# Cross-attention loop of a decoder block: a new order of its items, values and query masks through ScalarE, and the routing of the batch before the last inside the last loop

### Which function is being tuned?

```python
# cross-attention, 16 heads of 8 columns
qh = (q @ Wq.T + bq); kh = (k @ Wk.T + bk); vh = (v @ Wv.T + bv)      # split into heads
scores = jnp.einsum('bhqd,bhkd->bhqk', qh, kh) / np.sqrt(D_K)
scores = jnp.where(mask, scores, -1000000000.0)
weights = jax.nn.softmax(scores, axis=-1)
out = jnp.einsum('bhqk,bhkd->bhqd', weights, vh)
return out @ Wo.T + bo                                                # heads joined again
# experts
logits = -dist2 + jnp.einsum('bld,ed->ble', x, rw) + rb               # dist2: to 16 keys
topv, topi = jax.lax.top_k(logits, TOP_K)                             # TOP_K = 4
w = jax.nn.softmax(topv, axis=-1)
hidden = jax.nn.gelu(jnp.einsum('bld,efd->blef', x, w1) + b1, approximate=False)
exp_out = jnp.einsum('blef,edf->bled', hidden, w2) + b2
sel = jnp.take_along_axis(exp_out, topi[..., None], axis=2)
fused = jnp.sum(w[..., None] * sel, axis=2)
```

### Which lines change?

- The items of the loop stand in another order. `turn0` of a batch comes in that batch's own loop (half step 15) instead of the next one's, `n3`, `lg`, `turn1`, `tr`, `proj` come earlier, and `chosen`, `weigh`, `stats`, the inverse root and `refine` move with them.
- The last batch's loop has a list of its own (`T_LAST`). It takes the batch before the last through all of its routing, with `normal_rows` on VectorE; the counts get an item of their own, `pl`. The tail keeps the last batch alone.
- From batch 2 on, ScalarE copies the values half of `kv0` and `kv1` out of the bank, without the bias, and GpSimd adds the bias as it writes `VX`. ScalarE also makes the query masks from batch 2 on.
- At the start of the expert stage VectorE does `stage_low(0)` ahead of `x_low(0)`.

```diff
--- before.py
+++ after.py
@@ -359,16 +359,18 @@
         T_NEXT = ((("kv0", 1), "e2"), (("kv1", 1), "e3"), (("k0", 1), "e2"), (("k1", 1), "e3"), (("s0", 0), "e2"),
                   (("nx", 3), "e3"), (("k2", 1), "e2"), (("pq", 3), "e3"), (("q0", 1), "e2"), (("ks", 0), "e3"))
         T_NEXT_AT = (2, 3, 7, 8, 9, 11, 12, 13, 14, 14)
-        T_LOOP = (("s1", 0, 0), ("k3", 1, 1), ("n3", -2, 2), ("turn0", -1, 3), ("lg", -2, 4), ("q1", 1, 5),
-                  ("kv0", 2, 6), ("turn1", -1, 7), ("kv1", 2, 8), ("tr", -1, 9), ("s0", 1, 10), ("proj", -1, 11),
-                  ("k0", 2, 12), ("k1", 2, 13), ("q0", 2, 14), ("k2", 2, 15))
-        T_TAIL = (("turn0", B - 1), ("n3", B - 2), ("lg", B - 2), ("turn1", B - 1), ("tr", B - 1), ("proj", B - 1),
-                  ("n3", B - 1), ("lg", B - 1), ("tr", B))
-        DVE_KINDS = ("kv0", "kv1", "turn0", "turn1", "lg", "tr", "proj", "ks", "pq")
+        T_LOOP = (("s1", 0, 0), ("n3", -2, 1), ("lg", -2, 2), ("k3", 1, 3), ("turn1", -1, 4), ("q1", 1, 5),
+                  ("kv0", 2, 6), ("kv1", 2, 7), ("tr", -1, 8), ("s0", 1, 9), ("proj", -1, 10), ("k0", 2, 11),
+                  ("k1", 2, 12), ("q0", 2, 13), ("k2", 2, 14), ("turn0", 0, 15))
+        T_LAST = (("s1", 0, 0), ("n3", -2, 1), ("lg", -2, 2), ("turn1", -1, 4), ("tr", -1, 5), ("proj", -1, 7),
+                  ("n3", -1, 11), ("lg", -1, 12), ("pl", -1, 14), ("turn0", 0, 15))
+        T_TAIL = (("turn1", B - 1), ("tr", B - 1), ("proj", B - 1), ("n3", B - 1), ("lg", B - 1), ("pl", B - 1))
+        DVE_KINDS = ("turn0", "turn1", "lg", "tr", "proj", "pl", "ks", "pq")
+        STATS_AT, ROOT_AT, REFINE_AT = (11,) * (B - 1) + (7,), (12,) * (B - 1) + (8,), (13,) * (B - 1) + (9,)
         DVE_ITEMS = (("k0", 0), ("k1", 0), ("k2", 0), ("k3", 0), ("nx", 0), ("nx", 1), ("nx", 2))
 
         def on_vector(x):
-            return x[0] in DVE_KINDS or x in DVE_ITEMS
+            return x[0] in DVE_KINDS or x in DVE_ITEMS or (x[0] in ("kv0", "kv1") and x[1] < 2)
 
         def pair(hs):
 
@@ -385,7 +387,7 @@
 
         def t_loop(b):
 
-            return [((n, b + d), hs) for n, d, hs in T_LOOP if 0 <= b + d < B]
+            return [((n, b + d), hs) for n, d, hs in (T_LOOP if b < B - 1 else T_LAST) if 0 <= b + d < B]
 
         T_ORDER = (list(T_FIRST) + list(T_NEXT) + [(x, "t") for b in range(B) for x, _ in t_loop(b)]
                    + [(x, "t") for x in T_TAIL])
@@ -573,7 +575,8 @@
 
                 wait(g, pv_done, R * G * (c - 1))
                 g.wait_ge(*t_emptied("kv1", c))
-                g.tensor_copy(VX[:, c % 2, :, :, 0:8], heads(VST[:, :, :])).then_inc(vx_rdy, 1)
+                g.tensor_tensor(VX[:, c % 2, :, :, 0:8], heads(VST[:, :, :]),
+                                heads(bkv_x[:, D:2 * D].unsqueeze(1).broadcast_to([P, TM, D])), ALU.add).then_inc(vx_rdy, 1)
 
             def q_features(c, half):
 
@@ -688,7 +691,7 @@
                 if b >= 2:
                     send_ready(b - 2)
                     send(b - 2, 0)
-                if b:
+                if 0 < b < B - 1:
                     normal_rows(g, b - 1)
             send(B - 3, 1)
             for c in (B - 2, B - 1):
@@ -785,7 +788,13 @@
 
                 src = t_bank(n, c)
                 act.wait_ge(t_full, T_AT[n, c] + 1)
-                if n == "nx":
+                if n in ("kv0", "kv1"):
+                    j = int(n[2])
+                    act.wait_ge(k_rdy, 2 * c + j + 1)
+                    if j == 0:
+                        act.wait_ge(vx_rdy, c)
+                    ins = act.copy(VST[:, 2 * j:2 * j + 2, :], src.rearrange("p (t c) -> p t c", c=2 * D)[:, :, D:2 * D])
+                elif n == "nx":
                     ins = act.copy(xnTx[:, 512 * c:512 * c + 512], src)
                 elif n == "n3":
                     ins = act.copy(XT3[:, :], src[:, 0:TN * P])
@@ -819,6 +828,12 @@
                 if c >= 2:
                     act.wait_ge(e_full, 2 * HS * (c - 1))
                 act.activation(MBT[:, c % 2], MT8[:, c % 2], ACT.Copy, bias=-BIG, scale=BIG).then_inc(mbt_rdy, 1)
+
+            def mask_q_next(c):
+
+                act.wait_ge(m_in[c % 2], 16 * (c // 2 + 1))
+                act.wait_ge(mx_rdy, 2 * H * (c - 1))
+                act.activation(MB[:, c % 2], M8[:, c % 2], ACT.Copy, bias=-BIG, scale=BIG).then_inc(mb_rdy, 1)
 
             def inverse_root(c):
 
@@ -894,18 +909,18 @@
                         out_copy_x(b, 0)
                     if b + 1 < B and hs == 2:
                         mask_k(b + 1)
-                    if b >= 2 and hs == 6:
+                    if b >= 2 and hs == 4:
                         pick_weights(b - 2)
-                    if b and hs == 13:
+                    if b + 2 < B and hs == 8:
+                        mask_q_next(b + 2)
+                    if b == B - 1 and hs == 13:
+                        pick_weights(B - 2)
+                    if b and hs == ROOT_AT[b]:
                         inverse_root(b - 1)
                     for (n, c), at in here:
                         if at == hs and not on_vector((n, c)):
                             t_copy(n, c)
-            t_copy("n3", B - 2)
             out_copy_x(B - 1, 1)
-            pick_weights(B - 2)
-
-
             inverse_root(B - 1)
             t_copy("n3", B - 1)
             pick_weights(B - 1)
@@ -1110,11 +1125,11 @@
                     for tt in range(TN):
                         ins = pe.matmul(dst[:, tt * E:(tt + 1) * E], XT3[:, tt * P:(tt + 1) * P], kw[:, :],
                                         start=True, stop=True)
-                elif n == "tr":
-                    for tt in range(TN) if c < B else ():
+                elif n in ("tr", "pl"):
+                    for tt in range(TN) if n == "tr" else ():
                         ins = pe.transpose(bps[:, tt * P:(tt + 1) * P], On[:, tt, :], ident[:, :])
-                    if c:
-                        pe.wait_ge(pick_rdy, c)
+                    if n == "pl" or 1 <= c <= B - 2:
+                        pe.wait_ge(pick_rdy, c + (n == "pl"))
                         pe.matmul(bps[:, N:N + E], tri_bf[:, :], PK[:, 0, :], start=True, stop=True)
                         pe.matmul(bps[:, N + E:N + 2 * E], tri_bf[:, :], PK[:, 1, :], start=True, stop=False)
                         pe.matmul(bps[:, N + E:N + 2 * E], ones_bf[:, :], PK[:, 0, :], start=False, stop=True)
@@ -1309,7 +1324,7 @@
 
             pe.wait_ge(mx_rdy, 2 * H * B)
             pe.wait_ge(e_rdy, HS * B)
-            pe.wait_ge(*t_emptied("tr", B))
+            pe.wait_ge(*t_emptied("pl", B - 1))
             pe.wait_ge(map_rdy, 1)
             rows_turn(0)
             rows_turn(1)
@@ -1445,12 +1460,13 @@
                 dve.wait_ge(t_full, T_AT[name, c] + 1)
                 if n == 0:
                     wait(dve, kf_rdy, c * 3)
-                    wait(dve, vx_rdy, c)
+                    if c < 2:
+                        wait(dve, vx_rdy, c)
                 src = t_bank(name, c).rearrange("p (t c) -> p t c", c=2 * D)
                 dve.tensor_tensor(KV[:, 2 * n:2 * n + 2, :], src[:, :, 0:D],
                                   bkv_x[:, 0:D].unsqueeze(1).broadcast_to([P, 2, D]), ALU.add).then_inc(k_rdy, 1)
-                dve.tensor_tensor(VST[:, 2 * n:2 * n + 2, :], src[:, :, D:2 * D],
-                                  bkv_x[:, D:2 * D].unsqueeze(1).broadcast_to([P, 2, D]), ALU.add).then_inc(t_dve, 1)
+                if c < 2:
+                    dve.tensor_copy(VST[:, 2 * n:2 * n + 2, :], src[:, :, D:2 * D]).then_inc(t_dve, 1)
 
             def mask_q(c):
                 dve.wait_ge(m_in[c % 2], 16 * (c // 2 + 1))
@@ -1556,7 +1572,7 @@
 
             def tile_map():
 
-                dve.wait_ge(*t_emptied("tr", B))
+                dve.wait_ge(*t_emptied("pl", B - 1))
                 rch.step(dve.tensor_tensor(LOW[:], iota_f[:, :].unsqueeze(2).broadcast_to([P, E, E]),
                                            iota_f[:, :].unsqueeze(1).broadcast_to([P, E, E]), ALU.is_ge))
                 rch.link(dve.tensor_tensor(CNT[:, :], NEXT[:, :], first_f[:, :], ALU.subtract))
@@ -1587,12 +1603,13 @@
                     dve.tensor_tensor(On[:, :, 64 * q:64 * q + 64].rearrange("p t (h d) -> p t h d", d=HD), o[:, :, :, 0:8],
                                       rq.unsqueeze(3).broadcast_to([P, TN, H // 2, HD]), ALU.mult).then_inc(t_dve, 1)
                 elif n == "tr":
-                    if b < B:
-                        i = dve.tensor_copy(OnT[:, :], bps[:, 0:N])
-                        if b == 0:
-                            i.then_inc(t_dve, 1)
-                    if b:
+                    i = dve.tensor_copy(OnT[:, :], bps[:, 0:N])
+                    if not 1 <= b <= B - 2:
+                        i.then_inc(t_dve, 1)
+                    if 1 <= b <= B - 2:
                         place(b - 1)
+                elif n == "pl":
+                    place(b)
                 else:
                     xb = X[:, bass.ts(b, TN), :]
```

(32 more changed lines are left out.)

### What did one profiled run look like?

One profiled execution on the slowest core, in us unless ns is written; L12 is line 12 of the kernel. 1 busy time (PEld: TensorE's weight loads), 2 busy tenths in 40 slices (PEclk: granted clock), 3 DMA queues, 4 the chain that ended last, 5 costly groups with the idle time before them and its releaser, 6 DMA issues.

```text
span 913.0 us, 16635 instructions
## 1 busy us (share of the span) xinstructions
PE 712.6 (78%) x5443; PEld 473.9 (52%) x5484; DVE 678.3 (74%) x1656; ACT 578.6 (63%) x768; POOL 473.0 (52%) x566
## 2 busy tenths in 40 slices
PE   3346668778778775968999999999992499999970
PEld 2134436456455443633444444444441499999970
DVE  4769999999999997685778898888636255555544
ACT  2526889899899849124767657657651367777740
POOL 2226777686776957130212644645446266566660
PEclk9755555555555555655999999999995699999995
DMA  9970000000000200009020111000005122222218
GB/s 297 335 220 0 1 1 1 1 1 1 1 1 1 70 1 0 1 3 276 19 66 13 33 33 31 16 17 19 19 18 183 50 70 82 75 78 81 84 53 230
DMA packets 63011, 56.62 MB, mean 62 GB/s; under 512 B 9712, under 2 KB 57200, under 8 KB 62800
## 3 DMA queue, kind: packets, MB, share of 16 engines
q1 hardware_dynamic: 53648, 43.04, 16.4%
q0 software_dynamic: 5056, 10.43, 3.4%
q10 hardware_dynamic: 4224, 2.10, 0.9%
HBM read 25.97 MB, written 29.57 MB: 61 GB/s over the span
## 4 chain that ended last, share of the span: by engine, by line
PE 53%; DVE 20%; issue 10%; POOL 6%; ACT 5%; DMA 3%; ACTq 1%; DVEq 0%; SPq 0%; POOLq 0%
PE ops L1181 7%; PE slot L1290 6%; PE slot L1157 5%; PE slot L997 4%; PE slot L1165 4%; PE ops L1303 4%; DVE S_FB L1410 4%; DVE S_YZ L1439 4%; PE bps L1303 4%; DVE S_YZ L1428 3%; DVE X_junk L1469 3%; PE tps L1143 3%; PE bps L1034 2%; PE ops L1020 2%; POOL rows L674 2%
## 5 line engine op out<-in xcount | busy, mean ns | idle before, releaser
L567 POOL TENSOR_TENSOR S_YZ<-S_YZ 128x512 f32<-128x512 f32 x128 | 187.0, 1497 | 66.0 <-ACT S_YZ L756 65.8
L1469 DVE CUSTOM_DVE_ANT_0 X_junk<-tps,X_MB 128x512 bf16<-128x512 f32 x240 | 156.3, 688 | 45.2 <-PE tps L1143 44.4
L807 ACT ACTIVATE B_W<-slot 128x1024 f32<-128x1024 f32 x128 | 131.1, 1025 | 91.8 <-PE slot L1165 91.8
L704 POOL DMA_INDIRECT picks<-F_ROUT,F_GOAL x94 | 103.0, 1096 | 73.4 <-DVE F_ROUT L1804 53.5
L997 PE MATMUL slot<-S_UQT,S_UKT 32*128 32x256 f32 x256 | 81.9, 473 | 66.8 <-DVE S_YZ L1428 65.5
L1439 DVE SCALAR_TENSOR_TENSOR S_YZ<-S_YZ 128x1024 f32<-128x1024 f32 x64 | 111.3, 1759 | 0.0
L997 PEld LDWEIGHTS slot<-S_UQT,S_UKT 32*128 32x128 f32 x256 | 55.0, 295 | 94.4 <-DVE S_YZ L1428 72.5
L1410 DVE TENSOR_SCALAR S_FB<-slot 128x512 f32<-128x512 f32 x112 | 75.1, 684 | 18.6 <-PE slot L1001 17.6
L674 POOL DMA_INDIRECT rows<-B_ROW,B_IDX x64 | 63.0, 984 | 48.9 <-DVE B_ROW L1540 28.6
L1001 PE MATMUL slot<-S_GQT,S_GKT 32*128 32x256 f32 x256 | 83.9, 447 | 0.0
L1143 PE MATMUL tps<-X_KFT,X_QFT 24*128 24x512 f32 x240 | 81.4, 527 | 3.1 <-DVE X_MX L1469 1.0
(11 more groups left out here) (289 smaller groups left out, 1589.4 us busy)
## 6 DMA issues: line engine op xcount, KB each, us to landing
rows<-S_blank SPq DMA_DIRECT2D x17, 1040.0 KB, 12.3
F_RIN<-rows SPq DMA_DIRECT2D x47, 130.0 KB, 2.1
B_W<-w1T SPq DMA_DIRECT2D x16, 256.0 KB, 5.0
F_W<-w2T SPq DMA_DIRECT2D x16, 256.0 KB, 5.2
X_CT<-ctxT SPq DMA_DIRECT2D x8, 256.0 KB, 3.5
B_W<-picks SPq DMA_DIRECT2D x8, 256.0 KB, 8.4
B_W<-picks ACTq DMA_DIRECT2D x8, 256.0 KB, 9.0
picks<-F_ROUT,F_GOAL POOLq DMA_INDIRECT x94, 2.7
```

What stands on the lines that cost most here:

```text
L567: g.tensor_tensor(Y[:, n % YR], Y[:, n % YR], Zr[:, n % ZR], ALU.add).then_inc(f_rdy, 1)
L704: g.indirect_dma_start(out=picks[:, :], out_offset=bass.IndirectOffsetOnAxis(ap=GOAL[:, s, i:i + 1], axis=0), in_=ROUT[:, s, i, :], in_off ...
L807: act.activation(W[:, at:at + 2, 2 * j:2 * j + 2, :].rearrange("p h t n -> p h (t n)"), E_BANKS[k % 2][:, :, :], ACT.Exp, scale=SCALE).the ...
L1469: dve.tensor_tensor_reduce(out=junk[:, i, :], in0=bank, in1=MB[:, c % 2, t, :], scale=1.0, scalar=-3.0e38, op0=ALU.add, op1=ALU.max, accum ...
```

### How fast was the old version?

| what | before |
|---|---|
| time, median of 3 (lowest to highest) | 908.61 us (907.77 to 908.77) |
| profiled execution: time, span | 914.84 us, 913.0 us |
| TensorE matmul busy | 712.6 us (78%) |
| VectorE busy | 678.3 us (74%) |
| ScalarE busy | 578.6 us (63%) |
| GpSimd busy | 473.0 us (52%) |
| mean granted TensorE clock | 0.766 of full |

### What was expected?

TensorE was taken to set the loop's pace, and the tail's routing and GpSimd sends the end. Gains of 1.5 (loop), 3.6 (tail) and 1.3 us (expert stage) sum to 6.4 us, giving 902.2 us, range 896.5 to 906.5.

### Did it help?

The kernel now needs 0.83% more time.

| what | before | after |
|---|---|---|
| time, median | 908.08 us | 916.79 us |
| ratio, 95% interval | | 1.0083 (1.006 to 1.0106) |
| profiled execution: time, span | 914.84, 913.0 us | 921.52, 919.3 us |
| first to last exponential of the cross-attention loop | 265.37 us | 278.03 us |
| end of the last products to the end of the last send's issue | 29.71 us | 25.02 us |

The kernel became 0.8% slower. The three lower rows are from the two traces: the tail and the start of the expert stage gave 4.7 and 1.4 us back, but the loop took 12.7 us more, and the last products ended 0.8 us later behind the last exponential (3.04 us against 2.20). What else differs between the two profiled executions (2.9 us less ahead of the loop, 1.8 us more from the first expert matmul on) lies in code that the change leaves all but as it was.

The account below looks back on a forecast made before the run.

Parts of the forecast that it names:

- the tail: After the loop: only batch 7 is left to route and send, so the last send ends some 3.6 us earlier.
- the work taken off VectorE: Cross-attention loop: query mask and two value additions leave VectorE, about 1.6 us per batch; gain 0.25 us for six batches, 1.5 us.
- The rival that it named: Loop: ScalarE waits for VectorE's keys before emptying values; seven loops each lose 1.5 us or more, 914 us; slower 0.06.
- 711.3 us: Tail before the change: taken as the end of GpSimd's sixteenth send issue, giving 1.23 us for each send.
- The added items: Last loop: batch 6's items, placed there by the change, add about 1.3 us of TensorE, an estimate.
- the weight subtraction: Start of the expert stage: 0.70 us, with its register loads about 1.3 us, leaves the path.

### Why was the prediction wrong?

The prediction was 902.2 us, faster; the kernel took 916.8 us, 0.8% more than before.

**Main cause.** The change moved GpSimd's work for the values from a copy of 0.62 us to an addition of 1.28 us, and moved VectorE's choice of experts so that a small cast of it falls into that addition. The cast did not finish until GpSimd did: it took 0.57, 0.89, 1.22, 1.23 and 1.24 us in batches 2 to 6, where it takes 0.17 us alone. VectorE works in order, so the row maxima behind the cast came late, TensorE waited for them, and in two batches the granted clock then fell to 1.2 GHz. With one wait that held the addition back until the choice was done, and nothing else changed, the kernel took 906.8 us instead of 916.8, and its loop was 8.6 us shorter: 4.8 us in the half step that the cast made late, and most of the rest in half steps that had run at the lower clock. With a copy of 0.63 us in the addition's place (and the bias left out) the kernel took 907.0 us, and the cast took at most 0.57 us: its length follows GpSimd's.

The Trainium skill, "SBUF — State Buffer", section "Who interferes with whom", has a rule for this: VectorE and GpSimd share a pair of ports as an exclusive lock, casts can want it, and whichever instruction starts first keeps it until its end while the other "fully blocks". The trace agrees: in each of batches 2 to 6 the cast started while GpSimd's addition ran and ended within 0.05 us of its end. The maxima, which read one of their two operands from PSUM, were not held up: 688 ns on average against 689 before.

**The step that failed.** The prediction took the loop to be set by TensorE and counted a gain of 1.5 us for the work taken off VectorE, with the sentence that ScalarE and GpSimd, which take that work, are not what the loop waits for. In fact the loop took 12.7 us more. The forecast went by what the maxima had waited for in the kernel before, and that was TensorE. GpSimd was idle for half of the time there. But an engine with time to spare held another one up while it ran, and which VectorE instruction would stand beside the new addition was left out of the sum. The 1.5 us themselves were not there either: with masks and values' copies back on VectorE, batches 0 to 2 took the same times to within 0.04 us.

**The order, a smaller part.** With the choice of experts back in its old half steps the kernel took 904.0 us, and its loop was 2.6 us shorter than that of the kernel which only avoids the meeting. With the parts of the choice in neighbouring half steps, the half step behind them took 2.40 us even without the meeting, and 1.75 us with the parts spread; the prediction had no term for it.

**The rival that it named.** It put the slower side down to ScalarE, which waits in order for VectorE's keys, and gave 914 us. The size was near, the mechanism was another one: ScalarE does wait, 8.6 us over eight copies, but with that work taken back the kernel took 919.3 us.

**The steps that held.** For the tail, 3.6 us were forecast, for routing the batch before the last inside the last loop. From the end of the last products to the end of the last send's issue it took 25.0 us instead of 29.7. The added items took some of that back: the last loop took 0.8 us more, and the last products ended 0.8 us later behind the last exponential, 1.6 us in all where 1.3 us had been estimated. That leaves 3.0 us. The forecast had also misread a row: 711.3 us is the end of the fifteenth issue, and the sixteenth ended at 712.6 us. With that end a send takes 1.31 us instead of 1.23, and the same sum gives 4.2 us, so part of the nearness is luck. For the start of the expert stage, 1.3 us were forecast for the weight subtraction, and the way from the last send's issue to the first expert matmul was 1.4 us shorter. These gains were hidden by the loop's loss. With the choice of experts back in its old half steps they show: from the last exponential to the first expert matmul that kernel took 34.0 us where the kernel before took 39.7, its loop took 1.4 us more than before, and its median is 4.2 us lower (904.0 against 908.2 us).

**What stays open.** Why the clock fell behind some of the stalls and not behind others of about the same length was not settled; its share of the loss differs between executions. Of the 1.4 us that the loop with the old places of the choice still takes more than before (266.78 against 265.37 us), 0.8 us are the last batch's items; where the rest comes from was not followed.

### What carries over to other kernels?

Before work is moved to an engine that seems idle, look in the timeline at what the other engines run at the place where it will land, in order of time: here a VectorE cast of 0.17 us that began while a GpSimd instruction ran ended only with it. A tiny instruction with an absurd mean duration in the list of groups (here 791 ns) was the sign of it. Where an in-order engine feeds the one that sets the pace, spread its side work over the steps, and price a stall together with the clock that may be lost behind it.

### What did the runs show of the hardware?

- A VectorE cast of 128 x 16 numbers took 0.17 us alone, up to 1.24 us where it began behind the start of a GpSimd addition of 1.28 us, and 0.57 us where it began behind the start of a GpSimd copy of 0.63 us. VectorE's row maxima of 128 x 512 numbers took 0.69 us beside that addition and without it.
- The granted TensorE clock fell to its lower level at the end of stretches of 3.6 and 3.8 us in which TensorE was busy for 2.53 and 2.78 us, and was 0.62 and 0.50 of full on average over the next 4 us; in one with 2.39 of 3.40 us it stayed at 1.00. With the masks and the values' copies back on VectorE it fell at the end of a stretch with 2.41 of 3.40 us. In the changed kernel the half steps behind the falls took 3.71 and 4.14 us instead of 2.36.
- GpSimd's addition of 128 x 512 numbers took twice as long as its copy of as many (1.28 against 0.62 us).
